# Expert stages in plain float32, with a small clear behind each GpSimd scatter

## The edit

The up product becomes one plain float32 matmul for each of the four blocks of 128 hidden columns, in place of three float32r ones. With it go the high and low parts of weights and rows, the copies that make them, and the resident up weights: ScalarE's queue loads each tile's up weights (256 KB) from DRAM into one of four buffers, six tiles ahead in its program order. The loop has twelve tiles a round with the last round unrolled, so that no tile beyond the 72 is loaded or turned. Rows and results have six buffers of their own in place of eight, the gated tile has three in place of two. On GpSimd the waits of `pace` go, and each scatter, of queued rows and of results, is followed by a memset of 64 float32 columns of a scratch tensor `spacer`, each at its own place in it. Nothing waits for a clear but the next round's first one, which waits for the round before's last.

Below is the core of the diff; the removed functions stand in full in the section on the kernel before.

```diff
-STEP = 8
+STEP = 12
 XTILES = -(-(TOKENS * TOPK // XROWS + NE - 1) // STEP) * STEP
-LOADED = XTILES + STEP
+SLOTS = 6
+LOADED = XTILES
+ROUNDS = XTILES // STEP
+WSLOTS = 4
+GSLOTS = 3
 RES_W = D + HEADS
 BT = HALVES * TPC
 RING = 4
+SPACER = 64
...
-        tile_up = [sb(f"tile_up{i}", [P, 2, 2 * HID], F32R) for i in range(2)]
+        tile_up = [sb(f"tile_up{i}", [P, 2 * HID]) for i in range(WSLOTS)]
...
+        xtile = [sb(f"xtile{i}", [P, XPARTS, ROW_W]) for i in range(SLOTS)]
+        result_row = [sb(f"result_row{i}", [P, XPARTS], I32) for i in range(SLOTS)]
+        ytile = [sb(f"ytile{i}", [P, XPARTS, D]) for i in range(SLOTS)]
...
+        xt = pair2("xt", [P, XROWS], F32)
+        gated = [sb(f"gated{i}", [P, HCH, XROWS]) for i in range(GSLOTS)]
...
+        LAST = ROUNDS - 1
+        GATED_FIRST, YTILE_FIRST = 1, 2
+
+        def done(f, t):
+
+            return t + (1 + f * XTILES)
+
+        def loaded(f, n, slots, at):
+
+            return n * (16 * (STEP // slots)) + 16 * (f * (XTILES // slots) + at // slots + 1)
+
+        def stored_before(f, n, at):
+
+            return n * (16 * XPARTS * (STEP // SLOTS)) + 16 * (XPARTS * (f * (XTILES // SLOTS) + at // SLOTS) + 1)
...
-        EXPERTS = [(up_raw, w_up), (wdown_sb[:], w_down)]
+        EXPERTS = [(wdown_sb[:], w_down)]
...
-                for t in range(STEP):
+                for t in range(SLOTS):
                     load(t, t)
-                with sp.Fori(0, XTILES // STEP) as n:
+                def reload(n, i):
+                    sp.wait_ge(gated_ready, done(f, n * STEP + i) + GATED_FIRST)
+                    load(n * STEP + (i + SLOTS), i % SLOTS)
+
+                with sp.Fori(0, LAST) as n:
                     for i in range(STEP):
-                        sp.wait_ge(gated_ready, n * STEP + (i + 1 + f * N_GATE))
-                        load(n * STEP + (i + STEP), i)
-                for i in range(STEP):
-                    sp.wait_ge(xtile_in[i], 16 * (LOADED // STEP) * (f + 1))
-                    sp.wait_ge(y_stored[i], 16 * (XPARTS * (XTILES // STEP) * (f + 1) + 1))
+                        reload(n, i)
+                for i in range(STEP - SLOTS):
+                    reload(LAST, i)
...
-            sp.dma_start(up_raw, w_up).then_inc(experts_in, 16)
...
-            def pace(m, pair):
-
-                if pair == 1:
-                    pool.wait_ge(attn_turned[1], m + 1)
...
+            def space(at, count):
+
+                if at == 0:
+                    pool.wait_ge(spaced, 1)
+                    pool.sem_clear(spaced)
+                clear = nc.gpsimd.memset(spacer[:, at, :], 0.0)
+                if at == count - 1:
+                    clear.then_inc(spaced, 1)
+
+            def scatter(m, s):
 
                 pool.wait_ge(place_ready, m)
                 pool.sem_inc(place_taken, 1)
                 for c in range(HALVES):
                     for j in range(TPC):
-                        if paced and c + j:
-                            pace(m, c * TPC + j)
-                            pool.sem_inc(place_taken, 1)
                         for k in range(TOPK):
                             at = (c * TPC + j) * TOPK + k
                             nc.gpsimd.indirect_dma_start(
                                 queue_dram, bass.IndirectOffsetOnAxis(ap=place_i[s][:, at:at + 1], axis=0),
                                 hffn[s][c][:, j, :], None).then_inc(queued[s][c], 16)
+                            space(at, BT * TOPK)
 
             def experts(f):
 
-                with pool.Fori(0, XTILES // STEP) as n:
+                with pool.Fori(0, ROUNDS) as n:
                     for i in range(STEP):
-                        pool.wait_ge(ytile_ready, n * STEP + (i + 1 + f * N_BACK))
+                        pool.wait_ge(ytile_ready, done(f, n * STEP + i) + YTILE_FIRST)
                         pool.sem_inc(place_taken, 1)
                         for h in range(XPARTS):
                             nc.gpsimd.indirect_dma_start(
-                                result_dram, bass.IndirectOffsetOnAxis(ap=result_row[i][:, h:h + 1], axis=0),
-                                ytile[i][:, h, :], None, bounds_check=NO_RESULT - 1, oob_is_err=False).then_inc(y_stored[i], 16)
+                                result_dram, bass.IndirectOffsetOnAxis(ap=result_row[i % SLOTS][:, h:h + 1], axis=0),
+                                ytile[i % SLOTS][:, h, :], None, bounds_check=NO_RESULT - 1, oob_is_err=False).then_inc(y_stored[i % SLOTS], 16)
+                            space(i * XPARTS + h, STEP * XPARTS)
...
-            pool.wait_ge(experts_in, 16 * len(EXPERTS))
-            nc.gpsimd.tensor_copy(up_hi[:], up_raw).then_inc(hi_ready, 1)
-            with pool.Fori(0, 2) as n:
-                scatter(n * 2 + 1, 1, True)
-                scatter(n * 2 + 2, 0, True)
-            scatter(5, 1, True)
-            scatter(6, 0, False)
-            scatter(7, 1, False)
-            scatter(8, 0, False)
+            nc.gpsimd.memset(spacer[:, STEP * XPARTS - 1, :], 0.0).then_inc(spaced, 1)
+            with pool.Fori(0, BATCH // 2) as n:
+                scatter(n * 2 + 1, 1)
+                scatter(n * 2 + 2, 0)
...
                 def silu_up(t, i):
 
-                    act.wait_ge(up_ready, t + (2 + f * N_UP))
-                    at = (i + 1) % 2
+                    act.wait_ge(bias_ready, done(f, t))
+                    act.wait_ge(up_ready, done(f, t))
                     for h in range(HCH):
-                        last = nc.scalar.activation(gated[at][:, h, :], ps_up[at][:, h, :], ACT.Silu, bias=tile_bias[(i + 1) % STEP][:, h:h + 1])
+                        last = nc.scalar.activation(gated[i % GSLOTS][:, h, :], ps_up[i % 2][:, h, :], ACT.Silu, bias=tile_bias[i % STEP][:, h:h + 1])
                     last.then_inc(silu_ready, 1)
 
-                def split_x(t, i):
-
-                    act.wait_ge(xtile_turned, t + (4 + f * N_TURN))
-                    nc.scalar.activation(xt_parts[(i + 3) % 2][:, 0, :], ps_xt[(i + 3) % 2], ACT.Copy).then_inc(xhi_ready, 1)
-
-                def weights(t, i, e):
-
-                    nc.scalar.activation(tile_up[i % 2][:, 0, :], up_hi[:, bass.ds(e * (2 * HID), 2 * HID)].bitcast(F32), ACT.Copy).then_inc(whi_ready, 1)
+                def empty_x(t, i):
+
+                    act.wait_ge(xtile_turned, done(f, t))
+                    nc.scalar.activation(xt[i % 2][:], ps_xt[i % 2], ACT.Copy).then_inc(xt_ready, 1)
+
+                def weights(i, e):
+
+                    nc.scalar.dma_start(tile_up[i % WSLOTS][:], w_up[:, bass.ds(e * (2 * HID), 2 * HID)]).then_inc(tile_up_in[i % WSLOTS], 16)
+
+                def steps(n, left):
+
+                    first = n * STEP
+                    e = read(mybir.EngineType.Activation, tile_expert[0:1, bass.ds(first + 2 + WSLOTS, min(STEP, left - 2 - WSLOTS))], NE - 1)
+                    for i in range(STEP):
+                        if i + 2 < left:
+                            silu_up(first + i + 2, i + 2)
+                        if i + 2 + WSLOTS < left:
+                            weights(i + 2 + WSLOTS, e[i])
+                        if i + 4 < left:
+                            empty_x(first + i + 4, i + 4)
 
                 act.wait_ge(table_ready, f + 1)
-                act.wait_ge(lo_ready, f + 1)
-                e = read(mybir.EngineType.Activation, tile_expert[0:1, 0:2], NE - 1)
-                for t in range(-3, 0):
-                    if t + 2 >= 0:
-                        weights(t, t, e[t + 2])
-                    if t + 1 >= 0:
-                        silu_up(t, t)
-                    split_x(t, t)
-                with act.Fori(0, XTILES // STEP) as n:
-                    first = n * STEP
-                    e = read(mybir.EngineType.Activation, tile_expert[0:1, bass.ds(first + 2, STEP)], NE - 1)
-                    for i in range(STEP):
-                        weights(first + i, i, e[i])
-                        silu_up(first + i, i)
-                        split_x(first + i, i)
+                e = read(mybir.EngineType.Activation, tile_expert[0:1, 0:2 + WSLOTS], NE - 1)
+                for t in range(WSLOTS):
+                    weights(t, e[t])
+                empty_x(0, 0)
+                empty_x(1, 1)
+                for t in range(2):
+                    silu_up(t, t)
+                    weights(t + WSLOTS, e[t + WSLOTS])
+                    empty_x(t + 2, t + 2)
+                with act.Fori(0, LAST) as n:
+                    steps(n, 2 * STEP)
+                steps(LAST, STEP)
...
+                def up(n, i):
+
+                    t = n * STEP + i
+                    pe.wait_ge(xt_ready, done(f, t))
+                    pe.wait_ge(tile_up_in[i % WSLOTS], loaded(f, n, WSLOTS, i))
+                    if not (isinstance(t, int) and t < 2):
+                        pe.wait_ge(gated_ready, done(f, t - 2) + GATED_FIRST)
                     for h in range(2 * HCH):
```

(210 more changed lines are left out.)

31 lines of the change are left out of this document (removed).

## The program it belongs to

```python
x = x + attn_a(layernorm(x))      # (8, 1024, 128)
x = x + ffn(layernorm(x))
x = x + attn_b(layernorm(x))
x = x + ffn(layernorm(x))

def ffn(x):                       # 8 experts, 2 for each token, hidden width 256
    scores = x @ Wr.T + br
    idx = top_k(scores + biases, 2)
    val = softmax(scores)[idx]; val = val / val.sum()
    h = x @ Wl1[n] + bl1[n]       # 128 -> 512, for the experts n in idx
    a, b = h[:256], h[256:]
    y[n] = (silu(a) * b) @ Wl2[n] + bl2[n]
    return sum(val[n] * y[n])
```

## The kernel as it stood

| | |
|---|---|
| Time, median of 3 runs | 1178.69 us (1174.30 to 1183.17) |
| The profiled execution's own time | 1180.62 us |
| Its span in the profile | 1178.7 us |
| PE busy | 813.0 us (69%) |
| PE weight loads (PEld) busy | 665.4 us (56%) |
| DVE busy | 906.6 us (77%) |
| ACT busy | 669.0 us (57%) |
| POOL busy | 632.1 us (54%) |
| Mean granted PE clock | 0.805 of full speed |
| First expert stage (336.65 to 544.19 us): PE, DVE, ACT, POOL busy | 189.82, 153.78, 129.00, 142.26 us |
| PE clock in that stretch, and share of the DMA engines | 0.97, 0.35 |

### Profiler output for the unedited kernel

One profiled execution on the slowest core, in us unless ns is written; L12 is line 12 of the kernel. 1 busy time (PEld: TensorE's weight loads), 2 busy tenths in 40 slices (PEclk: granted clock), 3 DMA queues, 4 the chain that ended last, 5 costly groups with the idle time before them and its releaser, 6 DMA issues.

```text
span 1178.7 us, 21163 instructions
## 1 busy us (share of the span) xinstructions
PE 813.0 (69%) x5110; PEld 665.4 (56%) x5111; DVE 906.6 (77%) x2976; ACT 669.0 (57%) x1788; POOL 632.1 (54%) x597
## 2 busy tenths in 40 slices
PE   4687787866249999992675676657642299999930
PEld 2466666655149999992242344334322299999930
DVE  4688888875728777782599999999986387777757
ACT  2776666661136666663775766666422266666645
POOL 3005555564537777775117557655653477777740
PEclk9788877875569999996678677778765599999975
DMA  8013221222323333333121223121119433333349
GB/s 254 19 54 88 85 86 55 75 76 65 99 68 101 103 92 102 94 94 103 55 72 54 71 92 99 44 80 43 54 34 262 86 93 101 95 99 97 92 136 322
DMA packets 144880, 111.79 MB, mean 95 GB/s; under 512 B 15779, under 2 KB 135724, under 8 KB 144464
## 3 DMA queue, kind: packets, MB, share of 16 engines
q1 hardware_dynamic: 126928, 77.58, 24.2%
q0 software_dynamic: 17920, 33.88, 8.9%
HBM read 62.84 MB, written 50.64 MB: 96 GB/s over the span
## 4 chain that ended last, share of the span: by engine, by line
PE 40%; DVE 31%; issue 10%; ACT 7%; POOL 6%; DMA 5%; DVEq 1%; SPq 0%; POOLq 0%; ACTq 0%
PE banks L965 8%; PE banks L946 6%; PE banks L948 5%; PE banks L947 5%; POOL queue_dram L508 5%; DVE rope_c L1414 4%; DVE stats L1095 3%; PE banks L828 3%; PE banks L854 2%; PE banks L882 2%; PE banks L842 2%; PE banks L955 2%; DMA out<-xmid 2%; DVE top L1371 1%; PE banks L861 1%
## 5 line engine op out<-in xcount | busy, mean ns | idle before, releaser
L519 POOL DMA_INDIRECT result_dram<-ytile,result_row x288 | 284.6, 988 | 131.4 <-DVE ytile L1259 71.9
L508 POOL DMA_INDIRECT queue_dram<-hffn,place_i x192 | 226.3, 1178 | 187.7 <-DVE place_i L1177 113.8
L946 PE MATMUL banks<-xt_parts,tile_up 128*128 128x256 f32 x584 | 177.1, 303 | 12.6 <-DVE tile_up L1253 12.5
L1239 DVE SCALAR_TENSOR_TENSOR gated<-banks,tile_bias,gated 128x256 f32<-128x256 f32 x292 | 127.8, 479 | 65.3 <-ACT gated L690 64.5
L947 PE MATMUL banks<-xt_parts,tile_up 128*128 128x256 f32 x584 | 164.9, 282 | 0.0
L948 PE MATMUL banks<-xt_parts,tile_up 128*128 128x256 f32 x584 | 164.7, 282 | 0.0
L690 ACT ACTIVATE gated<-banks,tile_bias 128x256 f32<-128x256 f32 x292 | 122.4, 470 | 65.5 <-PE banks L948 60.0
L965 PE MATMUL banks<-wdown_sb,gated 128*128 x1152 | 152.9, 275 | 0.0
L965 PEld LDWEIGHTS banks<-wdown_sb,gated 128*128 128x128 f32 x1152 | 140.4, 191 | 0.6
L508 POOL DMA_INDIRECT queue_dram<-xtiles,place_i x64 | 66.6, 1041 | 113.9 <-DVE place_i L1177 84.0
L946 PEld LDWEIGHTS banks<-xt_parts,tile_up 128*128 128x128 f32 x584 | 111.9, 192 | 19.2 <-issue 16.4
(11 more groups left out here) (210 smaller groups left out, 2001.4 us busy)
## 6 DMA issues: line engine op xcount, KB each, us to landing
xtiles<-queue_dram SPq DMA_DIRECT2D x160, 130.0 KB, 2.2
qkv<-result_dram SPq DMA_DIRECT2D x24, 512.0 KB, 4.2
x_dram<-xres SPq DMA_DIRECT2D x32, 256.0 KB, 2.5
result_dram<-ytile,result_row POOLq DMA_INDIRECT x288
xin<-x SPq DMA_DIRECT2D x16, 256.0 KB, 4.9
xold<-x SPq DMA_DIRECT2D x16, 256.0 KB, 4.5
expo<-w_up SPq DMA_DIRECT2D x2, 2048.0 KB, 10.2
xin<-x_dram SPq DMA_DIRECT2D x16, 256.0 KB, 2.9
```

Of the source, the lines that this page charges most:

```text
L508: nc.gpsimd.indirect_dma_start(queue_dram, bass.IndirectOffsetOnAxis(ap=place_i[s][:, at:at + 1], axis=0), hffn[s][c][:, j, :], None).then ...
L519: nc.gpsimd.indirect_dma_start(result_dram, bass.IndirectOffsetOnAxis(ap=result_row[i][:, h:h + 1], axis=0), ytile[i][:, h, :], None, boun ...
L946: nc.tensor.matmul(ps_up[at][:, h, :], hi, xt_parts[at][:, 0, :], start=True, stop=False)
L1239: last = nc.vector.scalar_tensor_tensor(gated[at][:, h, :], ps_up[at][:, HCH + h, :], tile_bias[(i + 1) % STEP][:, HCH + h:HCH + h + 1], g ...
```

## Timing with the edit

New time over old: 1.0172, so slower.

The changed kernel takes 1198.71 us (median of 10 runs, 1196.48 to 1203.59), the kernel before 1179.47 us beside it (10 runs). The ratio is 1.0172, with a 95% interval of 1.0149 to 1.0194: 1.7% slower, clear of noise. The profiled execution of the changed kernel took 1197.77 us, with a span of 1195.5 us and a mean granted clock of 0.809.

The account below looks back on a forecast made before the run. PE bounds the expert stages, GpSimd close behind. Rounds cost 23 us more a stage, clears 2.7 us; the subtraction gives back 4 us, prologue and overrun some 4 us: about 17 us a stage, 34 us over two, 1213 us, range 1186 to 1246.

Parts of the forecast that it names:

- The main cause: Expert stages, PE: four float32 up matmuls take 1.78 us, so a tile needs 2.89 us, 0.39 us more.
- GpSimd as a second limit: Expert stages: a clear of 0.17 us behind each scatter brings two scatters to about 2.9 us a tile.
- the round ends: Expert stages: six round ends of 0.75 us in place of nine, beside 72 tiles at about 2.92 us.
- the way into the stage: Before each expert stage: the vanished subtraction of the weights' low parts gives back 4 us; sixteen clears cost 2.7 us.
- the prologue and the overrun tiles: Expert stages: the shorter prologue and the missing overrun tiles save some 4 us.
- the missing pacing waits: Attention and mixing stages: fuller on VectorE, so unpaced scatters and clears should move them little.

## Review

### Why the prediction was right in its direction and range, and nearly twice too large in size

**The main cause.** The four float32 up matmuls cost PE 1.73 us a tile, the twelve float32r ones 1.39 us, and PE sets the pace of both expert stages. A tile went from 2.50 us to 2.84 us, and with the up product alone put into the kernel before, the time rose from 1178.01 us to 1214.49 us. The whole change cost 19.2 us, so its other parts gave back some 17 us of those 36.5 us. With half of its down matmuls left out the changed kernel fell from 1198.71 us to 1167.35 us, until GpSimd's two scatters set the pace at 2.62 us a tile. So neither the loading of each tile's weights from DRAM nor the new loop holds the tile at 2.84 us, and the granted clock, 1.00 in the stages' steady part before and after, doesn't either. The prediction named this cause. Its price, twice the time of the down matmuls or 1.78 us, was 0.05 us too high.

The Trainium skill, page "FP8 and Floating Point Precision", section "TensorE Precision Notes", states that a true float32 matmul makes four passes through the array. If a float32r matmul is taken as one pass, the trace agrees nearly: a float32 matmul took 1.73 / 4 = 0.43 us and a float32r one 1.39 / 12 = 0.116 us, a ratio of 3.7.

**What failed: GpSimd as a second limit.** The prediction added a clear of 0.17 us to each scatter's 1.28 us, came to 2.9 us a tile, and set the tile at 2.92 us. The clear was sized rightly (0.18 us) but most of it lies in the 0.30 us that stood between two scatters anyway, and 0.16 us stay idle: a scatter with its clear comes every 1.31 us, in place of 1.29 us. With its clears left out the changed kernel took 1197.55 us, not measurably less. The tile took 2.84 us; 72 times 0.08 us is 5.8 us a stage, of which 0.05 us a tile are the price of the up matmuls and 0.03 us what the prediction set on top for the two engines together.

**What failed: the round ends.** The prediction kept six pauses of 0.75 us, 4.5 us a stage. The changed kernel's PE shows none, 60.00 us busy in a stretch of 60 us. In the kernel before, the pause was 1.32 us for eight tiles: PE waited for VectorE's copy of the next weights, which stood behind VectorE's own stop at the round's end. VectorE's timeline in the kernel before, with its idle time of 1.24 us ahead of the round's first operation:

```profile
411.73 0.22 DVE L1231 SCALAR_TENSOR_TENSOR result_row<-xtiles,expert_all 128x2 int32<-128x2 f32 x1 [1.24 <-issue]
411.86 0.42 DVE L1253 CAST tile_up<-up_lo 128x512 fp32r x1
```

PE's next up product began at 412.43 us, behind that copy. GpSimd's sixteen scatters of such a round, 1.29 us apart, fill 20.6 of its 21.32 us, so by an estimate from these numbers the old kernel could have won back at most 0.7 us a round by losing the pause. The slower PE alone shortens it to 0.68 us, as the run with only the up product changed, 23.40 us a round of eight tiles, shows; in the changed kernel, whose weights come by DMA and whose up product runs two tiles ahead of the down product, nothing of it is left. Which of these two took the rest wasn't separated.

**What was right, with another size: the way into the stage.** The prediction took off 4 us a stage for VectorE's subtraction, beside which one scatter took 5.20 us, and put on 2.7 us for sixteen clears. The subtraction of the weights' low parts left the way into the stage: the last series of scatters before the first stage takes 22.0 us (304.77 to 326.81 on the chain) in place of 24.9 us (309.16 to 334.08). The clears there cost 0.03 us for each scatter, 0.5 us a series, and not 2.7 us.

**What failed: the prologue and the overrun tiles.** The prediction took off 4 us a stage for a shorter prologue and for tiles beyond the 72 that are no longer loaded. The saving didn't come: outside its tiles a stage takes 220.25 - 204.5 = 15.8 us, before 206.9 - 191.9 = 15.0 us. From the first load to the first down product the first stage takes 12.7 us (329.95 to 342.69) in place of 9.8 us (337.38 to 347.14), so the prologue grew by 3 us: three up products stand ahead of the first down product where two stood, and the first two took 3.62 and 2.45 us on PE's timeline, behind 29 us without work and at a mean granted clock of 0.68 (333 to 342 us), where later ones take 1.89 us at 1.00. At the stage's end this comes back, as the last four tiles' down products follow each other quickly, within 5.2 us (535.65 to 540.85), but GpSimd is left to store them at 1.31 us a scatter: from the last down product to the first result read back it takes 9.4 us (540.85 to 550.20) in place of 8.7 us (535.63 to 544.28). The kernel before had loaded its overrun tiles by 536.25 us, 8.0 us ahead of that read.

**What wasn't foreseen.** The first series of scatters begins at 88.47 us in place of 92.65 us. From there the attention batches keep their period: 189.5 us to the seventh series in both kernels, so the missing pacing waits gave and took nothing, as forecast. The bias row that the first projection waits for lands 1.25 us earlier (18.33 us on the chain, 19.58 us before). The rest of the head start stays open. Part of it may be spread between executions, since the kernel before with only the up product changed began its first series at 90.99 us. With a GpSimd copy of the old size put back into the changed kernel the series began at 89.25 us, so the missing copy is not where it comes from.

**The sum.** The forecast's terms add up to 17.5 us a stage (22.8 us for the rounds, 1.3 us less on the way in, 4 us less in the prologue), which it rounded to 17 us, 34 us in all. The stages cost 13.4 us each, and the faster way to them gives back 9.3 us, which with the final sums' 0.6 us leaves 16.8 us in the profiles and 19.2 us between the medians. Against the profiles the forecast was too high by 17.5 - 8.4 = 9.1 us a stage: 10.2 us from the tile and the round ends, 3.4 us from the way in, the head start included, and 0.3 us from the final sums, less 4.8 us of prologue saving that didn't come. There is luck in this: the 4.5 us too much for the round ends and the 4 us of saving that didn't come nearly cancel.

### What to carry to other kernels

Before the number of matmuls is cut by a wider type, compare PE's time a tile in both forms: here four float32 matmuls were dearer than twelve float32r ones, and the copies that fell away stood on engines with time to spare. A small instruction may fit into a gap that the engine leaves anyway, as a clear of 0.18 us did between GpSimd's scatters, so read the distance from one long instruction to the next and not the sum of busy times. A pause at a loop's end costs when the engine that sets the pace waits in it. Here a slower PE alone shortened it from 1.32 to 0.68 us; whether the weights' own DMA or the up product made two tiles ahead removed the rest stays open.

### What the runs showed of the hardware that was not expected

A VectorE operation with two operands in SBUF stopped for as long as a GpSimd copy ran. With the copy put back, VectorE's two strided multiplications, 1.29 us together in the changed kernel, began at 25.47 us and ended at 30.16 us, 1.15 us after the copy had ended at 29.01 us. The kernel before shows the same, and the reverse of it with a scatter. The first row is from the changed kernel, the others are two stretches of the kernel before:

```profile
25.16 1.29 DVE L1295 TENSOR_TENSOR rope<-qkv,rope_s 128x512 f32<-128x512 f32 x2
...
26.79 1.23 DVE L1291 TENSOR_TENSOR rotated<-qkv,rope_c 128x1024 f32<-128x1024 f32 x1 [8.10 <-ACT qkv L610]
27.21 4.26 POOL L539 CAST up_hi<-expo 128x4096 fp32r<-128x4096 f32 x1 [6.96 <-DMA wdown_sb<-w_down]
...
27.93 4.69 DVE L1295 TENSOR_TENSOR rope<-qkv,rope_s 128x512 f32<-128x512 f32 x2
...
319.68 4.42 DVE L1223 TENSOR_TENSOR up_lo<-expo,up_hi 128x4096 fp32r<-128x4096 f32 x1
```

The copy seems held in its turn by the VectorE operation that was at work when it began: in both kernels it ends 3.45 us after that operation's end (31.47 - 28.02 and 29.01 - 25.56 us).

Beside the last of the rows above the chain has a scatter of queued rows that began at 319.74 us and took 5.20 us: it ended at 324.94 us, 0.84 us after VectorE's subtraction, about its usual time of 0.96 us.

The Trainium skill, page "SBUF — State Buffer", section "SBUF: two separate sides", states that GpSimd and VectorE share a port pair as an exclusive lock, which a VectorE operation with two SBUF inputs takes against a GpSimd operation that reads SBUF, and that whichever comes second waits for the whole of the other. The trace agrees in both directions: 4.69 us in place of 1.29 us for VectorE, 5.20 us in place of 0.96 us for the scatter.
